# Turning softmax probabilities by DMA transposes instead of TensorE, with scores computed up to two chunks ahead

### Which function is being tuned?

```python
# per core: x is [2048, 1024] f32
kv = x @ W.T; K, V = kv[:, :1024], kv[:, 1024:]
scores = x @ K.T + causal_mask          # 2048 x 2048, the queries are x itself
x1 = layernorm(x + (x + softmax(scores) @ V))
xp = x1 shifted by one token
r  = sigmoid((mu_r * x1 + (1 - mu_r) * xp) @ W_r.T)
k  = square(relu((mu_k * x1 + (1 - mu_k) * xp) @ W_k.T))
y  = layernorm(x1 + r * (k @ W_v.T))
```

### Which lines change?

The exponentials are no longer turned on TensorE. ScalarE and VectorE split `PROB` before the turn, into a high and a low bf16 half side by side in `PH`, and a DMA transpose on SyncE's queue turns both halves at once into `PT`. `PT` has three buffers up to chunk 12 and two from chunk 11; `PH` has two, and one from chunk 7. The short chunks (3, 2, 1, 0) get bank 4 or 5 for their scores and a `PROBS` tile of their own, and `SCORES` says which score blocks TensorE does in each iteration. The loads on SyncE's queue are spread between the transposes. The turns of the finished rows (`flip_x`) stay on TensorE. Buffer addresses, the waits of `flip_x` and the order of VectorE's and ScalarE's other work are moved to suit; that part is left out here.

```diff
-ORDER = [15, 3, 14, 2, 13, 1, 12, 0, 11, 10, 9, 8, 7, 6, 5, 4]
+ORDER = [15, 3, 14, 2, 13, 1, 0, 12, 11, 10, 9, 8, 7, 6, 5, 4]
...
-    PT = [at(f"PT{i}", [128, 1024], BF16, oD + 8 * KB + i * 2 * KB) for i in range(2)]
+    PROBS = at("PROBS", [128, 512], F32, oD + 28 * KB)
+
+    PH = [at(f"PH{i}", [128, 1024], BF16, o) for i, o in enumerate([oD + 24 * KB, oD + 26 * KB, oST + 4 * STG_B])]
+    PT = [at(f"PT{i}", [128, 1024], BF16, o) for i, o in enumerate([oD + 8 * KB, oD + 10 * KB, oD + 30 * KB])]
...
+    FIRST = [(15, 0), (15, 1), (15, 2), (15, 3), (3, 0)]
+    SCORES = {15: [(14, 0), (14, 1)], 3: [(14, 2), (14, 3), (2, 0)], 14: [(13, 0), (13, 1)],
+              2: [(13, 2), (13, 3), (1, 0), (0, 0)], 13: [(12, 0), (12, 1)], 1: [(12, 2), (12, 3)],
+              0: [(11, 0)], 12: [(11, 1), (11, 2)], LAST: []}
+    for q in range(11, LAST, -1):
+        SCORES[q] = [(q - 1, g) for g in range(G(q - 1))]
+
+    def ended(blocks):
+
+        return [c for c, g in blocks if g == G(c) - 1]
+
+    def place(q, g):
+
+        w = wid(q, g)
+        return PS[g][:, 0:w] if q > 3 else PS[5][:, 0:w] if q == 0 else PS[4][:, 0:w]
+
+    def prob(q, g):
+
+        w = wid(q, g)
+        return PROB[:, g * 512:g * 512 + w] if q > 3 else PROBS[:, 256:384] if q == 0 else PROBS[:, 0:w]
+
+    def there(q, g):
+
+        if q == 0:
+            return 2
+        p = before(q)
+        while p is not None and (G(p) <= g or (p > 3) != (q > 3)):
+            p = before(p)
+        return p
+
+
+    PTI, NPT, OLDPT, PHI, OLDPH, lastt, lasth = [], [], [], [], [], {}, {}
+    for k in range(40):
+        i = k % 3 if k < first(11) else k % 2
+        j = k % 2 if k < first(7) else 2
+        PTI.append(i)
+        OLDPT.append(lastt.get(i))
+        NPT.append(1 if OLDPT[k] is None else NPT[OLDPT[k]] + 1)
+        PHI.append(j)
+        OLDPH.append(lasth.get(j))
+        lastt[i], lasth[j] = k, k
+
+    def turned(wait, k):
+
+        wait(ld_pt[PTI[k]], 16 * NPT[k])
...
-        for n in range(12, N["u8"][1]):
+        for n in range(12, N["xq2"][0] + 5):
             load(n)
 
-        sy.wait_ge(pe_pv, first(12) + 4)
-        for m in (4, 3):
-            load_slot(0, m, ld_w[0])
-        for n in range(N["u8"][1], N["u11"][1]):
-            load(n)
-        sy.wait_ge(pe_s, first(8) + 3)
-        for m in (0, 1):
-            load_slot(0, m, ld_w[0])
-        store_unit(11)
-        for i in range(2):
-            sy.wait_ge(st_xt[i], 16 * (POS[11] + 1))
-        sy.wait_ge(st_zero, 32)
-        load_unit(0)
-        load_unit(1)
-        load_slot(0, 5, ld_w[0])
-        sy.wait_ge(st_w, 32 * 12)
-        load_slot(0, 6, ld_wg)
-        load_unit(2)
-        load_slot(0, 2, ld_wg)
-        load_unit(3)
-        for i in range(2):
-            sy.wait_ge(st_xt[i], 16 * (POS[7] + 1))
-        for x in (4, 5, 6, 7):
+        def turn(q, g):
+
+            k, w = first(q) + g, wid(q, g)
+            sy.wait_ge(v_pt, k + 1)
+            if OLDPT[k] is not None:
+                sy.wait_ge(pe_pv, OLDPT[k] + 1)
+            sy.dma_start_transpose(out=PT[PTI[k]][:, 0:2 * w].rearrange("p (c s) -> p c s", s=128),
+                                   in_=PH[PHI[k]][:, 0:2 * w]).then_inc(ld_pt[PTI[k]], 16)
+
+        def loads(a, b):
+            for n in range(a, b):
+                load(n)
+
+
+
+        for q in ORDER:
+            for g in range(G(q)):
+                if (q, g) == (13, 3):
+                    loads(*half("xq2", 5, 8))
+                elif (q, g) == (11, 2):
+                    loads(N["u9"][0] + 1, N["xq1a"][0] + 1)
+                    sy.wait_ge(pe_pv, first(12) + 4)
+                    load_half(0, 4, 0, ld_w[0])
+                elif (q, g) == (10, 2):
+                    loads(N["u10"][0], N["xq1b"][0] + 1)
+                    load_half(0, 4, 1, ld_w[0])
+                elif (q, g) == (9, 2):
+                    loads(*N["u11"])
+                turn(q, g)
+            if q == 0:
+                loads(N["u8"][0], N["u9"][0] + 1)
+            elif q == 11:
+                loads(*half("xq1a", 1, 4))
+            elif q == 10:
+                loads(*half("xq1b", 1, 4))
+            elif q == 9:
+                load_slot(0, 3, ld_w[0])
+                sy.wait_ge(pe_s, first(8) + 3)
+                load_slot(0, 0, ld_w[0])
+                store_unit(11)
+                for i in range(2):
+                    sy.wait_ge(st_xt[i], 16 * (POS[11] + 1))
+                sy.wait_ge(st_zero, 32)
+                load_unit(0)
+                load_unit(1)
+            elif q == 8:
+                load_slot(0, 1, ld_w[0])
+            elif q == 7:
+                load_unit(2)
+                load_slot(0, 5, ld_w[0])
+            elif q == 6:
+                load_unit(3)
+                sy.wait_ge(st_w, 32 * 12)
+                load_slot(0, 6, ld_wg)
+            elif q == 5:
+                load_slot(0, 2, ld_wg)
+                for i in range(2):
+                    sy.wait_ge(st_xt[i], 16 * (POS[7] + 1))
+                load_unit(4)
+        for x in (5, 6, 7):
             load_unit(x)
...
+        def scores(blocks):
+            for q, g in blocks:
+                if (q, g) in ((11, 0), (7, 0), (3, 0)):
+                    staged(N[{11: "xq2", 7: "xq1b", 3: "xq0"}[q]][1] - 1)
+                x = XQ[q // 4]
+                c = slice((q % 4) * 128, (q % 4 + 1) * 128)
+                w, p = wid(q, g), there(q, g)
+                if p is not None:
+                    te.wait_ge(a_exp, first(p) + g + 1)
+                elif q == 15 and g < 3:
                     te.wait_ge(v_p, 60)
                 else:
                     te.wait_ge(v_p, 64)
+                if q < 2:
+                    te.wait_ge(a_xt, t_x(3, 1 - q) + 1)
                 for dc in range(NCH):
-                    mm = triple(PS[g][:, 0:w], (x[0][:, dc, c], x[1][:, dc, c]),
+                    mm = triple(place(q, g), (x[0][:, dc, c], x[1][:, dc, c]),
                                 (K[g][0][:, dc, 0:w], K[g][1][:, dc, 0:w]), dc == 0, dc == NCH - 1)
                 mm.then_inc(pe_s, 1)
...
-        def flip_p(q, g):
-            e = t_p(q, g)
-            te.wait_ge(a_exp, first(q) + g + 1)
-            bank_free(e)
-            for j in range(wid(q, g) // 128):
-                c = g * 512 + j * 128
-                mm = te.transpose(PS[4 + e % 2][:, j * 128:(j + 1) * 128], PROB[:, c:c + 128], IDN)
-            mm.then_inc(pe_t, 1)
...
-        scores(15, range(4))
+        scores(FIRST)
         for q in ORDER:
             n = G(q)
-            prev, nxt = before(q), after(q)
-            if n == 1:
-
-                scores(nxt, range(1))
-                flip_p(q, 0)
-                scores(nxt, range(1, G(nxt)))
+            prev = before(q)
+            if q == LAST:
+                product(0, 1, (0, 1, 2))
+                product(0, 2, (0, 1, 2))
+            elif q == 3:
+                scores(SCORES[q][0:2])
+                flip_x(15, 0)
+                scores(SCORES[q][2:])
+            elif q == 13:
+                for i in range(2):
...
             else:
-                flip_p(q, 0)
-                flip_p(q, 1)
-                if q == LAST:
-                    product(0, 1, (0, 1, 2))
-                    product(0, 2, (0, 1, 2))
-                else:
-                    scores(nxt, range(G(nxt)))
+                scores(SCORES[q])
             for g in range(n):
-                if 1 <= g < n - 1:
-                    flip_p(q, g + 1)
                 if g == n - 1 and q < 15 and n > 1:
                     flip_x(prev, 0)
                 if g == 0 and q < 15:
                     te.wait_ge(v_z, POS[q])
-                te.wait_ge(v_pt, first(q) + g + 1)
-                pt = PT[(first(q) + g) % 2]
-                nj = wid(q, g) // 128
+                turned(te.wait_ge, first(q) + g)
+                pt = PT[PTI[first(q) + g]]
+                w = wid(q, g)
+                nj = w // 128
                 for j in range(nj):
-                    ph, pl = pt[:, j * 128:(j + 1) * 128], pt[:, 512 + j * 128:512 + (j + 1) * 128]
+                    ph, pl = pt[:, j * 128:(j + 1) * 128], pt[:, w + j * 128:w + (j + 1) * 128]
                     vh, vl = V[g][0], V[g][1]
                     beg, end = g == 0 and j == 0, g == n - 1 and j == nj - 1
                     te.matmul(PS[6], ph, vh[:, j, 0:512], start=beg, stop=False)
...
         def low_p_t(q, g):
             k, w = first(q) + g, wid(q, g)
             ve.wait_ge(a_pt, k + 1)
-            minus(PT[k % 2][:, 512:512 + w], PT[k % 2][:, 0:w],
-                  PS[4 + t_p(q, g) % 2][:, 0:w]).then_inc(v_pt, 1)
+            h = PH[PHI[k]]
+            minus(h[:, w:2 * w], h[:, 0:w], prob(q, g)).then_inc(v_pt, 1)
...
                 sc.wait_ge(v_negm, POS[q] + 1)
-            p = before(q)
-            while p is not None and G(p) <= g:
-                p = before(p)
+            p = there(q, g)
             if p is not None:
```

(168 more changed lines are left out.)

36 lines of the change are left out of this document (13 added, 23 removed).

### What did one profiled run look like?

One profiled execution on the slowest core, in us unless ns is written; L12 is line 12 of the kernel. 1 busy time (PEld: TensorE's weight loads), 2 busy tenths in 40 slices (PEclk: granted clock), 3 DMA queues, 4 the chain that ended last, 5 costly groups with the idle time before them and its releaser, 6 DMA issues.

```text
span 1197.1 us, 18505 instructions; the slowest of 8 cores (1184.1 to 1197.1 us)
## 1 busy us (share of the span) xinstructions
PE 1160.6 (97%) x6264; PEld 615.7 (51%) x6264; DVE 606.3 (51%) x906; ACT 447.6 (37%) x737; POOL 271.9 (23%) x355
## 2 busy tenths in 40 slices
PE   6999999999999999999999999899999999999896
PEld 3444444444444455454555557788874444444342
DVE  4644445350311224256554456666666675476864
ACT  4533332230201111043332334566565443346663
POOL 0000000000000011111011234533323333277872
PEclk9999999999999999999999999999999999999998
DMA  7735563633210022248658534665535653667661
GB/s 182 199 107 135 173 149 97 169 96 97 69 38 1 18 73 70 71 117 268 179 176 236 188 114 135 189 194 181 178 115 181 198 167 124 175 195 235 220 232 70
DMA packets 105836, 173.87 MB, mean 145 GB/s; under 512 B 7952, under 2 KB 59408, under 8 KB 105744
## 3 DMA queue, kind: packets, MB, share of 16 engines
q1 hardware_dynamic: 98416, 147.00, 41.9%
q0 software_dynamic: 7328, 25.69, 6.5%
HBM read 108.18 MB, written 64.49 MB: 144 GB/s over the span
## 4 chain that ended last, share of the span: by engine, by line
PE 86%; DMA 4%; DVE 3%; POOL 2%; issue 2%; ACT 2%; SPq 0%; DVEq 0%; POOLq 0%; ACTq 0%
PE ps L638 23%; PE ps L639 23%; PE ps L640 23%; DMA TP<-ka 3%; PE ps L807 2%; PE ps L805 2%; PE ps L803 2%; PE ps L802 2%; PE ps L806 2%; PE ps L804 2%; PE ps L720 1%; PE ps L729 1%; DMA ka<-OUT 1%; DMA STG<-x 0%; DVE SN L1036 0%
## 5 line engine op out<-in xcount | busy, mean ns | idle before, releaser
L1036 DVE TENSOR_TENSOR OUT<-SN,ps 128x512 f32<-128x512 f32 x94 | 64.1, 681 | 42.6 <-PE ps L640 38.2
L570 POOL TENSOR_TENSOR SU<-TP 128x256 f32<-128x256 f32 x48 | 38.1, 794 | 192.5 <-DVE TP L983 136.5
L538 POOL DMA_DIRECT2D Z<-xtok x16 | 8.8, 554 | 291.5 <-PE ps L640 287.7
L1228 ACT ACTIVATE PROB<-ps,NEGM 128x512 f32<-128x512 f32 (+3 forms) x40 | 24.6, 621 | 130.9 <-DVE NEGM L935 130.9
L1036 DVE TENSOR_TENSOR SN<-SN,ps 128x512 f32<-128x512 f32 x72 | 49.2, 683 | 41.7 <-PE ps L640 40.8
L608 POOL DMA_DIRECT2D x1t<-XTS x32 | 24.4, 765 | 186.7 <-ACT XTS L1243 186.7
L834 DVE SCALAR_TENSOR_TENSOR PT<-PT,ps 128x512 bf16<-128x512 bf16 (+3 forms) x40 | 23.1, 603 | 63.8 <-ACT PT L1236 63.8
L573 POOL TENSOR_TENSOR SU<-TP,SU 128x256 f32<-128x256 f32 x48 | 43.1, 898 | 8.1 <-POOL SU L572 1.7
L548 POOL TENSOR_TENSOR RS<-VE,NEGH 128x1 f32<-128x1 f32 x32 | 18.2, 570 | 114.1 <-DVE VE L954 111.9
L1337 ACT ACTIVATE OUT<-OUT 128x512 f32<-128x512 f32 x32 | 20.1, 627 | 64.4 <-DVE OUT L1036 64.4
L1236 ACT CAST PT<-ps 128x512 bf16<-128x512 f32 (+3 forms) x40 | 19.8, 523 | 65.0 <-PE ps L720 64.9
(11 more groups left out here) (435 smaller groups left out, 3522.7 us busy)
## 6 DMA issues: line engine op xcount, KB each, us to landing
STG<-x1t SPq DMA_DIRECT2D x64, 256.5 KB, 4.6
STG<-x SPq DMA_DIRECT2D x56, 256.0 KB, 6.2
WA<-wc SPq DMA_DIRECT2D x28, 512.0 KB, 6.4
Z<-xtok POOLq DMA_DIRECT2D x16, 512.0 KB, 5.1
x<-Z POOLq DMA_DIRECT2D x16, 512.0 KB, 2.9
x1t<-XTS POOLq DMA_DIRECT2D x32, 256.0 KB, 3.4
ka<-OUT SPq DMA_DIRECT2D x32, 256.0 KB, 3.2
r<-OUT SPq DMA_DIRECT2D x32, 256.0 KB, 2.7
```

The source lines that it names most:

```text
L570: step(gp.tensor_tensor(s1, a21, a22, op=ALU.add))
L1036: ve.tensor_tensor(out, a, ps, op=ALU.add).then_inc(count, 1)
L1228: sc.activation(out=PROB[:, g * 512:g * 512 + w], in_=PS[g][:, 0:w], func=AF.Exp, bias=NEGM, scale=1.0, accum_out=Z4[:, g:g + 1]).then_inc ...
```

### How fast was the old version?

| what | value |
|---|---|
| time, median of 3 runs | 1200.11 us (1198.63 to 1200.78) |
| the profiled execution's own time | 1198.99 us |
| its span, slowest core (core 2) | 1197.1 us; the cores lie from 1184.1 to 1197.1 us |
| TensorE matmul busy | 1160.6 us (97%) |
| VectorE, ScalarE, GpSimd busy | 606.3, 447.6, 271.9 us |
| chain that ended last | 86% TensorE, 4% DMA, 3% VectorE |
| DMA | 173.87 MB, mean 145 GB/s |

### What happened to the run time?

New time over old: 0.9947, so faster.

The changed kernel took 1194.75 us (median of 20 executions) against 1201.01 us for the kernel before: a ratio of 0.9947, 95% interval 0.9930 to 0.9963, or 6.3 us. Faster, as forecast, but by less than half of the 16 us that the prediction named.

The account below looks back on a forecast made before the run. TensorE was taken to bound the attention (97% busy, chain 86% TensorE). Turns 17 plus old waits 6.9 less DMA waits 8 gave some 16 us gained, 1184 us, range 1170 to 1214.

Parts of the forecast that it names:

- What the turns were worth: TensorE, attention: removing 136 turns is worth 14.7 to 19.2 us by the distance of starts, say 17.
- The old waits: TensorE, in front of the turns: waits of 4.3 us (bank held by finished rows) and 2.6 us (first exponentials) go.
- What the DMA gives back: Chunks 11 to 8, two buffers: late third blocks lose 1 to 3 us four times, about 8 us.
- The slack argument: Chunks 11 to 8: TensorE wants the third block 5.6 us after it can be turned; the transpose takes 6.2 us or more.
- The other side: Transposes queue behind weight loads: 7 us four times, as much later, 56 against 24 us, near 1232 us; slower 0.24.
- How long a transpose takes: SyncE's queue: a 512-column block, both halves, 256 KB, taken as a plain 256 KB load, landing after 6.2 us.

### Why the prediction had the side right and the size wrong

**The cause of the small gain.** The change took the 136 turns of the probabilities off TensorE and gave them to DMA transposes on SyncE's queue, and TensorE then waited for transposes that stood behind loads for the next stage. The whole kernel gained 6.3 us (1201.01 to 1194.75). In the mean of eight cores the attention shrank by 3.6 us only (394.8 to 391.2): 13.6 us less work and 4.6 us less of other waits, against 14.6 us of new waits for transposes. The largest wait, 7.0 to 10.0 us on every core (8.4 in the mean), is for the first block of chunk 8. On core 6 that block was split at 633.6 us, its transpose was issued at 637.6 behind 4.9 MB of weights, stores and tokens, TensorE wanted it at 642.9 and it landed at 652.7. With these weights and stores issued 6 to 18 us later, from GpSimd's queue, the wait was gone on all eight cores and the attention took 385.0 us.

**What the turns were worth: about right, on the high side.** The prediction priced them at 14.7 to 19.2 us by the distance of starts, and took 17. TensorE's work in the attention fell by 13.6 us while 8.1 us more of it ran at the lower clock, which is up to 17.6 us at an equal clock. With 136 turns put back on TensorE in a kernel that kept the DMA transposes, its work rose by 11.4 us, or up to 14.1 at an equal clock, and the time by 0.83%, 10 us.

**The old waits: right, but others came.** It let all 6.9 us of TensorE's waits in front of the turns go, and they went; 2.3 us of other waits, for exponentials and for VectorE's rows, came in their place.

**What the DMA gives back: the step that failed.** The prediction sized it at 8 us, 1 to 3 us for the third block in each of chunks 11 to 8, where two buffers leave 5.6 us of slack. It measured 14.6 us of waits and up to 4 us of lower clock. The slack argument itself held in one chunk of four: the third block of chunk 11 was late by 0.9 to 2.3 us on six of the eight cores. Those of chunks 10, 9 and 8 were not late. What came late besides was the last or last two blocks of chunk 13 (1.0 to 2.4 us), where with three buffers no loss was expected, and the first blocks of chunks 10, 9 and 8: up to 1.8, 0.6 to 3.8, and 7.0 to 10.0 us. The prediction looked for the block with the least slack between buffers; it should have gone through SyncE's program and asked what is issued just ahead of each transpose. The diff has it in plain view: two slots, a unit's stores and two pairs of tokens between the last transpose of chunk 9 and the first of chunk 8.

**The other side, in part.** It named transposes behind weight loads as the way to a slower kernel and priced it at 7 us, four times over, and as much again in the chunks after and at the start of the feed-forward. That mechanism is the one at work, once at full size and a few times at up to 4 us, in first blocks and not in third ones. The wait at the start of the feed-forward did not grow; it went from 5.1 to 4.1 us.

**How long a transpose takes: the wrong measure.** It was taken from a plain load, 6.2 us; it measured 2.3 us at the least, 3.8 in the middle and 15.1 at most, by what stood ahead and what else moved. The Trainium skill, "Advanced Engine Details and Errata", section "X-Bar Transpose (TRN2)", says that these transposes run as fast as regular DMAs; the 3.8 us agree with it as far as they go, beside medians of 4.1 to 6.9 us for plain 256 KB loads.

**The lower clock was left out.** After the wait of 9.95 us on core 6, matmuls start 0.43 us apart in place of 0.216. Time at the lower clock within the attention rose from 4.3 to 12.4 us, so the waits cost up to 4 us on top of their own 14.6; the prediction had no term for it.

**Why simple reordering did not win it back.** SyncE's program is in order, for waits too. With the first two transposes of chunk 8 set ahead of the loads, SyncE waited for the blocks and began the loads 12 us later; the second and third block then came late by 1 to 9 us, and the time stayed at 0.9968 of the kernel before. With the loads in pieces between the transposes of chunks 8 and 7 no transpose there was late, but that of chunk 6 took 8.7 to 12.9 us to land, VectorE's rows came late behind it, and the time was 0.9951. With the first transposes of chunks 10 and 9 set ahead as well, the loads of the query tiles came late, VectorE waited for them, and the kernel was slower than before the change, 1.0068.

**What stays open.** How the wait divides between the order within SyncE's queue and DMA engines that are shared with another queue. Both delay a transpose. The order does: with the bytes out of the way, the first block of chunk 8 was in time on all eight cores. The sharing does: in that same run the transpose of the third block, 64 KB with nothing unfinished ahead of it on its own queue, took 7.8 to 9.7 us to land in place of 2.3 or 2.4, while GpSimd's queue moved 1.9 to 2.9 MB. The Trainium skill, "DMA: Bandwidth & Descriptors", section "Queues, rings and completion order", says that an engine takes one queue's descriptors in ring order and goes round between queues; by that a second queue would free the transposes from the bytes ahead, but not from sharing the engines. Two slots on GpSimd's queue at the early moment agree with it: the first block was in time on cores 0 to 3 and late by 10.0, 4.0 and 9.5 us on three of the others, and the ratio of 0.9926 (0.9893 to 0.9960) is not apart from 0.9947. What the new order of the scores is worth by itself, and why 1.8 us were gained behind the attention, was not measured.

### What carries over to other kernels?

When work moves from a compute engine to a DMA, price it by what stands ahead of it in the queue at the moment when it is due, one issue after the other, and by what other queues move then, and not by its own time or by the buffers alone. A load that was placed by "early enough" did no harm here until something with a deadline shared its queue; it then needed a place of its own, and moving it within one in-order program moved the wait, too, three times out of three. Count a new wait of TensorE with the time at the lower clock that follows it.

### What did the runs show of the hardware that was not expected?

SyncE was occupied 1.17 to 1.25 us (least and median) by the issue of one transpose, and turned blocks move in small packets: packets under 512 bytes rose from 7952 to 44048 on the page. Up to and around the long wait the DMA engines show the same share of busy time with much less moved, and in the last ten us a lower share with less still (core 6: time, busy us of TensorE, its weight loads, VectorE, ScalarE, GpSimd, then clock, DMA share, GB/s; a packet counts where it starts):

```profile
625.00:640.00 15.00, 15.00 (x75) 7.37 (x74) 10.19 (x21) 4.84 (x11) 2.63 (x4) 1.00 0.98 313
640.00:655.00 15.00, 5.05 (x20) 1.90 (x19) 1.35 (x4) 0.39 (x2) 0.58 (x1) 0.67 0.99 169
645.00:655.00 10.00, 2.15 (x6) 0.79 (x7) 1.35 (x4) 0.39 (x2) 0.00 (x0) 0.51 0.74 103
```

A transpose was held up by another queue alone: with nothing unfinished ahead of it on its own queue and 1.9 to 2.9 MB moving on GpSimd's, 64 KB took 7.8 to 9.7 us to land on eight cores in place of 2.3 or 2.4.
